# A ViT tower with a selective scan and 64 experts: merged projections, a deeper decay ring, and B spread on the unit matrix in image one

### Which function is being tuned?

```python
h = patches(x) @ W + b                                   # 192 tokens x 192
xc, z = split(layernorm(h) @ in_proj_w.T)                # 384 channels each
xs = silu(conv4(xc) + conv_b)
dtp, B, C = split(xs @ x_proj_w.T, [12, 12 + 64])
dt = softplus(dtp @ dt_proj_w.T + dt_proj_b)
A = -exp(A_log)                                          # 384 x 64
for t:  s = exp(dt[t] * A) * s + dt[t] * B[t] * xs[t];  y[t] = (s * C[t]).sum()
h = layernorm(2 * h + ((y + xs * D) * silu(z)) @ out_proj_w.T)
rw = top8(softmax(h @ router_w.T)), normalised
h = layernorm(h + sum_e rw[:, e] * ((silu(h @ wg[e]) * (h @ wu[e])) @ wd[e]))
```

### What does the change do?

- `x_proj` gives C and dt's input in one product of 76 columns instead of two; they are copied out as one tile `cd`, whose last row of ones takes dt's bias into the product. B for the late tokens is made by two products of 32 states each, so that one copy takes all of B.
- The softplus pieces of channel chunks 1 and 2 become one piece (for images two to four); the tail copy of `xs` goes.
- The ring of decays has seven places instead of three; decays are written up to three steps ahead instead of two.
- An expert pair has one tile, `hm`, through tanh, both products and the weighting, in a ring of eight; before, it had four tiles in rings of six.
- In image one (`unit_scaled`) the columns of B scale the unit matrix (128 columns), and `spread` is a product of u with that scaled matrix; in the other images it stays a transpose of the scaled u (384 columns).
- The slots of all pieces beside the steps are new, with slots of their own for the front of the second image, and the steps of the expert pairs are new.

```diff
-DA = 3
+DA = 7
+LEAD = 3
+GROW = 2
-MR = 6
+MR = 8
-MOE_STEPS = (19, 20, 22, 24, 25, 27, 28, 30, 31, 35, 36, 37, 38, 39, 40, 41,
-             43, 44, 45, 46, 48, 49, 50, 52, 53, 54, 56, 58, 59, 61, 62, 63)
-MOE_LAST = 29
+MOE_STEPS = (19, 20, 22, 23, 25, 26, 27, 29, 29, 34, 35, 36, 37, 38, 39, 40, 41, 42, 43, 44, 47, 47, 49, 50, 52, 54, 56,
+             58, 59, 60, 62, 63)
+MOE_LAST = (19, 20, 20, 21, 21, 22, 23, 23, 25, 26, 27, 28, 29, 30, 32, 33, 33, 34, 34, 35, 37, 38, 38, 40, 41, 41, 42,
+            43, 44, 44, 46, 47)
+PE_AT = dict(y01=3, y2=5, out_proj=16, h1T=20, router=22, wT=28, embed0=34, embed1=26, hnT=42, in0=45, in1=45, in2=52,
+             in3=40, in4=57, in5=57, x_proj=62, b_proj=63, dt0=64, dt12=70, uT01=85, uT2=87)
+PE_EARLY = dict(embed0=10, embed1=10, hnT=21, in0=22, in1=22, in2=30, in3=30, in4=39, in5=41, x_proj=47, b_proj=49, dt0=53,
+                dt12=56, uT01=77, uT2=80)
...
+def unit_scaled(G):
+
+    return G < GROUPS
...
+def decays_before(v):
+
+    return min(v + LEAD, v + 2 + v // GROW, NB * STEPS - 1) + 1
...
+        def scaled(G, j, late):
+            if unit_scaled(G):
+                return dT[:, G % DT, j, 0:128], idn[:, 0:128]
+            return dT[:, G % DT, j, :], uT[:, G // GROUPS % 2, late, :]
...
-                    mm = pe.matmul(pF[0:R, 0:T], xpw[:, c, 0:R], xs[:, p, c, 0:T], start=(c == 0), stop=(c == 2))
+                    mm = pe.matmul(pF[0:N + R, 0:T], xpw[:, c, 0:N + R], xs[:, p, c, 0:T], start=(c == 0), stop=(c == 2))
...
             def spread(v, e):
...
+                if G == 0:
+                    pe.wait_ge(s["uT_copied"], c + 1)
                 if at >= XS:
                     pe.wait_ge(s["scan_done"], at - XS + 1)
                 o, ch = pX[at % XS], slice(c * 128, (c + 1) * 128)
+                if unit_scaled(G):
+                    for a in range(2):
+                        pe.matmul(o[:, a * T:a * T + TA], uT[:, 0, 0, ch], dT[:, slot, 2 * e + a, 0:128], start=True,
+                                  stop=True, skip_group_check=True)
+                    pe.matmul(pair(o)[:, :, TA:T], uT[:, 0, 1, ch], dT[:, slot, 4 + e, 0:128], start=True, stop=True,
+                              skip_group_check=True).then_inc(s["x_made"], 1)
+                    return
...
-            def scale_u(G, e, ch):
+            def scale_u(G, e):
...
-                    act.activation(dT[:, G % DT, 2 * e + a, ch], uT[:, b % 2, 0, ch], ACT.Copy,
-                                   scale=bt[:, b % 2, n:n + 1]).then_inc(s["dT_act"], 1)
+                    n = a * N // 2 + g * 2 + e
+                    to, at = scaled(G, 2 * e + a, 0)
+                    act.activation(to, at, ACT.Copy, scale=bt[:, b % 2, n:n + 1]).then_inc(s["dT_act"], 1)
...
-                act.activation(gth[:, kk % MR, :], gate_bank(mb, k)[:, 0:T], ACT.Tanh, scale=0.5).then_inc(s["g_tanh"], 1)
+                    act.wait_ge(s["dn_done"], kk - MR + 1)
+                act.activation(hm[:, kk % MR, :], gate_bank(mb, k)[:, 0:T], ACT.Tanh, scale=0.5).then_inc(s["g_tanh"], 1)
...
-                    if v + 2 < NB * STEPS:
-                        decay(v + 2)
+                    for x in range(max(2, decays_before(v - 1)) if v > 0 else 2, decays_before(v)):
+                        decay(x)
...
-                for c in range(NC):
-                    at = (70, 70, SLOTS + 1)[c] if b == 0 else 73 + 4 * c
+                for c0, c1 in ((0, 1), (1, 2), (2, 3)) if b == 0 else ((0, 1), (1, 3)):
```

More of the change, by code:

```diff
@@ L44 @@
 EARLY = 2
-MOE_FIRST = 19
-MOE_STEPS = (19, 20, 22, 24, 25, 27, 28, 30, 31, 35, 36, 37, 38, 39, 40, 41,
-             43, 44, 45, 46, 48, 49, 50, 52, 53, 54, 56, 58, 59, 61, 62, 63)
-MOE_LAST = 29
+MOE_STEPS = (19, 20, 22, 23, 25, 26, 27, 29, 29, 34, 35, 36, 37, 38, 39, 40, 41, 42, 43, 44, 47, 47, 49, 50, 52, 54, 56,
[6 more added lines that the diff above has]
+                dt12=56, uT01=77, uT2=80)
+ACT_AT = dict(y01=2, y2=3, h1=21, h1T=19, lexp=25, rwT=30, out=40, hn=40, hnT=43, z0=52, conv=57, z12=56, x_proj=65,
+              dt0=67, dt12=70, uT01=86, uT2=90)
+ACT_EARLY = dict(hn=18, hnT=22, z0=35, conv=41, z12=49, x_proj=47, dt0=55, dt12=59, uT01=81, uT2=84)
+DVE_AT = dict(y01=5, y2=6, res=18, h1=17, logit=24, top=19, route=26, sum=36, out=36, h=38, hn=35, conv01=49, conv2=56,
+              z0=53, xs=60, z12=62, poly0=72, poly12=79)
+DVE_EARLY = dict(h=12, hn=15, conv01=28, conv2=38, z0=39, xs=45, z12=49, poly0=62, poly12=72)
+POOL_AT = dict(h1=18, hn=38, out=35)
+POOL_EARLY = dict(hn=14)
+SP_AT = dict(x=17, rw=21, out=39, c=70)
+SP_EARLY = dict(x=9, c=48)
 def log1p_coefficients():
@@ L71, with spread_before, pool_spread_before, at_pe @@
 LAST_DOWN = {moe_step(mb, PAIRS - 1) + 1: mb for mb in range(NB - 1)}
[L74 to L81, removed]
+def spread_before(G, e):
+    return 5 * G + (3, 5)[e]
+def pool_spread_before(G):
+    return G + 1
+def unit_scaled(G):
+    return G < GROUPS
+def at_pe(b):
+    return PE_EARLY if b == 1 else PE_AT
+def at_act(b):
+    return ACT_EARLY if b == 1 else ACT_AT
+def at_dve(b):
+    return DVE_EARLY if b == 1 else DVE_AT
+def at_pool(b):
+    return POOL_EARLY if b == 1 else POOL_AT
+def at_sp(b):
+    return SP_EARLY if b == 1 else SP_AT
+def decays_before(v):
+    return min(v + LEAD, v + 2 + v // GROW, NB * STEPS - 1) + 1
 class Background:
@@ L395, in front @@
                     keep_clock(pX[1], 3)
-                yield 45
+                yield at_pe(b)["in0"]
                 weights_wait(pe, b, "w_in_proj")
                 pe.wait_ge(s["hnT_ready"], 2 * b + 2)
-                in_proj(pF, 0)
-                yield 51
+                yield from in_proj(b, pF, 0)
+                yield at_pe(b)["in2"]
                 if b > 0:
                     pe.wait_ge(s["conv_ready"], 3 * b + 2)
-                in_proj(front_bank(b, pG[0]), 1)
-                yield 57
+                yield from in_proj(b, front_bank(b, pG[0]), 1)
+                yield at_pe(b)["in4"]
                 if b > 0:
@@ L407, in front @@
                     pe.wait_ge(s["gate_ready"], 3 * b + 1)
-                in_proj(front_bank(b, pM), 2)
-                yield 62
+                yield from in_proj(b, front_bank(b, pM), 2)
+                yield at_pe(b)["x_proj"]
                 if b == 0:
@@ L426, in front @@
                 for c in range(NC):
-                    pe.matmul(o[:, 384:448], xs[:, p, c, 0:TA], xpw[:, c, R:R + N], start=(c == 0), stop=(c == 2))
-                for c in range(NC):
[L429 to L433, removed]
+                    pe.matmul(o[:, 384:448], xs[:, p, c, 0:TA], xpw[:, c, N + R:], start=(c == 0), stop=(c == 2))
+                for r in range(2):
+                    states = slice(N + R + r * N // 2, N + R + (r + 1) * N // 2)
+                    for c in range(NC):
+                        mm = pe.matmul(o[r * 64:r * 64 + 64, 448:480], xs[:, p, c, TA:], xpw[:, c, states],
+                                       start=(c == 0), stop=(c == 2))
                 mm.then_inc(s["xp_done"], 1)
                 if b > 0:
-                    yield 66
-                    pe.wait_ge(s["bt_ready"], 3 * b + 3)
+                    yield at_pe(b)["dt0"]
+                    pe.wait_ge(s["bt_ready"], b + 1)
                     dt_proj(b, (0,))
-                    yield 69
+                    yield at_pe(b)["dt12"]
                     dt_proj(b, (1, 2))
@@ L451, in dt_proj @@
                     o = front_bank(b, pYa)[:, 0:T] if c == 0 else pF[:, (c - 1) * T:c * T]
[L452 removed]
+                    mm = pe.matmul(o, dtw[N:N + R + 1, c * 128:(c + 1) * 128], cd[N:N + R + 1, :], start=True, stop=True)
                 mm.then_inc(s["dtp_done"], 1)
@@ L643, in _ @@
                         gate_up(mb, k, 1)
-                    if b > 0 and st in (3, 5):
-                        back_y(b - 1, (0, 1) if st == 3 else (2,))
+                    if b > 0 and st == PE_AT["y01"]:
+                        back_y(b - 1, (0, 1))
+                    if b > 0 and st == PE_AT["y2"]:
+                        back_y(b - 1, (2,))
                     if v == 0:
@@ L695, in front @@
                 else:
-                    yield 55
+                    yield at_act(b)["z0"]
                     z_tanh_0(b)
-                    yield 59
+                    yield at_act(b)["conv"]
                     conv_tanh(b)
-                    yield 62
+                    yield at_act(b)["z12"]
                     z_tanh_12(b)
-                yield 66
+                yield at_act(b)["x_proj"] if b else SLOTS - 2
                 act.wait_ge(s["xp_done"], 2 * b + (1 if b == 0 else 2))
-                act.activation(dtr[:, :], pF[0:R, 0:T], ACT.Copy, scale=0.5).then_inc(s["dtr_ready"], 1)
+                if b == 0:
+                    act.wait_ge(s["ones_set"], 1)
+                else:
+                    act.wait_ge(s["c_out"], 16 * b)
@@ L705, in front @@
```

(86 more changed lines are left out.)

186 lines of the change are left out of this document (89 added, 97 removed).

### What did one profiled run look like?

How to read it: one execution, slowest core, us unless ns; L and a number is a source line. 1 busy time by engine, 2 the same in 40 slices (tenths; PEclk the granted TensorE clock), 3 DMA queues, 4 the chain that set the end, 5 groups by cost and what they waited for, 6 DMA issues and landing times. The chain is left out here.

```text
span 744.1 us, 14159 instructions
## 1 busy us (share of the span) xinstructions
PE 650.8 (87%) x4436; PEld 595.2 (80%) x4436; DVE 531.0 (71%) x994; ACT 520.5 (70%) x1368; POOL 513.3 (69%) x439
## 2 busy tenths in 40 slices
PE   8857768767969898899998899799998999998996
PEld 8645557556758787789997788699987999998996
DVE  2768767797878767978797767977796686844332
ACT  2689987979899658588888668688886686812111
POOL 0069967669888666688889666688887887842232
PEclk9869998878999999999999999999999999999999
DMA  8222110112105342444435342344344554413771
GB/s 222 87 75 65 43 57 30 46 43 75 43 25 145 75 138 67 118 137 143 120 100 151 102 117 86 117 132 143 103 124 133 173 157 150 117 55 104 210 207 56
DMA packets 51105, 79.84 MB, mean 107 GB/s; under 512 B 7340, under 2 KB 26232, under 8 KB 51032
## 3 DMA queue, kind: packets, MB, share of 16 engines
q1 hardware_dynamic: 49696, 78.59, 36.4%
q10 hardware_dynamic: 1336, 0.35, 0.3%
HBM read 77.93 MB, written 0.98 MB: 106 GB/s over the span
## 5 line engine op out<-in xcount | busy, mean ns | idle before, releaser
L1156 POOL TENSOR_TENSOR hc<-hs,cb 128x768 f32<-128x768 f32 x192 | 349.5, 1826 | 119.8 <-issue 59.2
L1028 DVE TENSOR_TENSOR_SCAN hs<-da,pX 128x384 f32<-128x384 f32 x384 | 352.6, 944 | 82.8 <-PE pX L533 59.8
L803 ACT ACTIVATE da<-dt,aneg 128x191 f32<-128x191 f32 x768 | 283.7, 444 | 75.0 <-DVE hs L1028 74.1
L531 PE MATMUL pX<-idn,dT 128*128 128x128 f32 x768 | 158.3, 289 | 54.2 <-DVE hs L1028 38.7
L587 PE MATMUL pG<-h1T,gu_w 96*128 96x192 f32 x864 | 176.5, 330 | 0.0
L531 PEld LDWEIGHTS pX<-idn,dT 128*128 128x128 f32 x768 | 95.4, 146 | 96.6 <-issue 56.7
L814 ACT ACTIVATE dT<-uT,bt 128x384 f32<-128x384 f32 (+1 forms) x264 | 144.2, 596 | 0.2
L587 PEld LDWEIGHTS pG<-h1T,gu_w 96*128 96x128 f32 x864 | 139.0, 193 | 0.6 <-issue 0.6
L547 PE MATMUL pYa<-idn,hc 128*128 128x128 f32 x512 | 106.2, 291 | 4.6 <-ACT yT L826 3.8
L599 PE MATMUL pM<-dn_w,hm 128*96 128x192 f32 x512 | 103.5, 327 | 6.5 <-issue 6.5
L533 PE MATMUL pX<-idn,dT 128*128 128x128 f32 x384 | 108.3, 282 | 0.0
(11 more groups left out here) (174 smaller groups left out, 586.2 us busy)
## 6 DMA issues: line engine op xcount, KB each, us to landing
gu_w<-wgu SPq DMA_DIRECT2D x128, 192.0 KB, 3.6
cb<-c_dram SPq DMA_DIRECT2D x64, 384.0 KB, 3.8
dn_w<-wd SPq DMA_DIRECT2D x128, 96.0 KB, 2.0
rwb<-rw_dram SPq DMA_DIRECT2D x64, 192.0 KB, 3.7
xb<-x SPq DMA_DIRECT2D x4, 192.0 KB, 3.2
inw<-in_w SPq DMA_DIRECT2D x1, 576.0 KB, 5.2
out<-outb SPq DMA_DIRECT2D x4, 144.0 KB, 3.6
outw<-out_w SPq DMA_DIRECT2D x1, 288.0 KB, 8.4
```

The source lines that it names most:

```text
L531: pe.matmul(o[:, a * T:a * T + TA], dT[:, slot, 2 * e + a, ch], idn[:, 0:128], start=True, stop=True, is_transpose=True, skip_group_check= ...
L803: act.activation(da[:, v % DA, a * T + 1:(a + 1) * T], dt[:, b % 2, c, 1:T], ACT.Exp, scale=aneg[:, c, n:n + 1]).then_inc(s["da_ready"], 1)
L1028: dve.tensor_tensor_scan(hs[:, v % HS, at], da[:, v % DA, at], pX[(2 * v + e) % XS][:, 0:2 * T], 0.0, ALU.mult, ALU.add).then_inc(s["scan_ ...
L1156: pool.tensor_tensor(hc[:, v % HC].rearrange("p e t a -> p e a t"), hs[:, v % HS].rearrange("p (e a t) -> p e a t", e=2, a=2), cb[:, G % C ...
```

### What were the times without the change?

| | before |
|---|---|
| median of 3 runs | 751.08 us (750.41 to 753.16) |
| profiled execution, its time | 745.98 us |
| its span | 744.1 us |
| TensorE matmul busy | 650.8 us, 87% |
| TensorE weight load busy | 595.2 us, 80% |
| VectorE busy | 531.0 us, 71% |
| ScalarE busy | 520.5 us, 70% |
| GpSimd busy | 513.3 us, 69% |
| mean granted TensorE clock | 0.956 |

### What was predicted before the run?

It took ScalarE to bound image one and TensorE to lead from 170 us and be nearly full from 500 us. 751 us less 12 in image one and 9 from 170 to 500 us gave 730 us, range 712 to 752.

### Faster or slower?

The kernel now needs 5.6% less time.

The changed kernel takes 710.27 us (709.18 to 710.81), before 752.12 us in the same rounds: ratio 0.944 [0.942, 0.947], 41.9 us faster. The profiled execution of after has a span of 708.3 us and a time of 710.16 us. That of before (745.98 us) was shorter than all its timed runs, so the two traces differ by 35.8 us only.

A forecast was written before the change was run, and what follows sets the result against it.

The forecast's parts named there:

- The ring: Decay ring of seven: decays run ahead of late scans; ScalarE's 29.8 us of waiting for the scan is not on the path by itself.
- The side work: 170 to 500 us: merged x_proj and softplus pieces and finer slots return 9 of the 38 us that TensorE idles.
- Image one: 35 to 170 us, read as bound by ScalarE: 120 to 125 us instead of 135, 12 us off.
- ScalarE's saving: Image one: scalings on 128 instead of 384 columns take 22 us off ScalarE, leaving about 95 us.
- TensorE's added 39 us: Image one: spreading by products adds six instructions per step, 39 us in all, part of it falling into gaps.
- The end: From 500 us on, TensorE nearly full: this stage keeps its time.
- The strongest rival: Added spread instructions cost 0.21 to 0.28 us each; image one held to 165 us, kernel about 772 us; slower had chance 0.12.

### Why was the prediction right in direction and wrong in place and size?

**The main cause.** The change is faster because ScalarE, which takes its work in order, no longer stands still in front of the scans' next inputs in images two and three; 27.5 of the 35.8 us between the two traces lie there. Its decays waited 55.6 us for scans in these images before and 0 us after, and the scans' wait for their spread fell from 35.2 to 12.7 us. Two parts do most of it, and were put into the kernel before one after the other. The kernel before with the ring of seven decays (and one tile per expert pair, which makes the room for it) took 734.7 us, 15.0 us less. With the merged x_proj on top, and the small edits that go with it, it took 721.0 us, another 13.7 us less. The unit matrix and the earlier gates of image one made it 717.8 us (the intervals overlap), the merged softplus 718.4 us (no difference; without the merged x_proj it had brought 7.1 us), and the new slots for the side pieces 710.3 us, 8.1 us less. Which of the slots brings that was not tried. Undone singly in the changed kernel, the ring costs 7.6 us, the slots 8.1 us, C and the copies of x_proj apart 6.9 us, and the unit matrix 2.2 us, which is less than the 3 us by which the kernel before itself moved between the rounds. The parts overlap: the ring is worth 15.0 us in the old kernel and 7.6 us in the new one.

**The ring: here the prediction failed first.** It said that ScalarE's waiting for the scan (29.8 us in 200 us) is "not on the path by itself", since the wait of the scan for its spread was what counted. With that wait removed in the old kernel (and one tile per expert pair, for whose tiles nothing had waited) the time fell by 15.0 us. A ScalarE that waits for a scan also begins every later piece late: the scalings for the spread, the copies of x_proj, the expert's tanh. So the scan's wait for the spread was in part the same delay, seen from the next engine: it fell from 35.2 to 27.6 us over images two and three in that kernel, and these two images got 11.9 us shorter. With a ring of three put back in the changed kernel ScalarE waited 24.1 us for scans again, the scans waited 25.1 us for their spread instead of 12.7 us, and two steps at the head of image two took 5.5 and 4.1 us instead of 2.1 and 3.1 us.

**The side work: the second step that failed.** The prediction put merged x_proj, merged softplus and slots into one term and let it return 9 of the 38 us that TensorE idles in images two and three. TensorE's idle time there fell by 19.6 us (37.9 to 18.3), and its busy time by another 8.0 us (287.4 to 279.4) with about as many instructions (2,011 and 2,026). The busy time had been read as fixed work; the granted clock, 0.97 and 0.99 in the two images before and 0.99 and 1.00 after, has a part in its fall that is not separated. The term had to be read at one place, where dt's input waited for C's product. In the kernel before, ScalarE stood there for 2.8 us per image; with the ring of seven it came earlier and stood for 5.49 us, and with C in the product of dt's input for 2.81 us; its copies there went from 0.96 to 0.36 us. The eight steps around it (33 to 40 of an image) went from 33.7 us, both before and with the ring, to about 30 us. Merged softplus, which stood in the same term, added nothing to that.

**Image one: both costs seen, the balance wrong.** Forecast were 12 us from the scaled unit matrix, by reading the image as bound by ScalarE. Image one got 4.1 us shorter, and not by the unit matrix: with transposes put back from its second group on, image one took 132.3 us instead of 134.5 us, and images one and two together the same to 0.1 us. ScalarE's saving was estimated at 22 us and its busy time fell by 16.3 us, 13.1 us of it by the unit matrix (103.7 us busy with products, 116.8 us with transposes): a third of the columns takes 0.39 us instead of 0.61 us, not half. TensorE's added 39 us were sized well: at the end of the image one spread holds it for 0.73 us with products and for 0.35 us with transposes, which makes 36 us for the 96 spreads, an estimate from these two rows. Its busy time rose by only 18.2 us, while its granted clock rose from 0.86 to 0.96. But the forecast's own 98 and 39 us make 137 us for TensorE, above the 120 to 125 us that it then gave to the image. What decides is the step with hardly any side work: 2.1 us with products, TensorE having no gap, and 1.8 us with transposes. With products the first 16 steps of the image took 45.5 us and with transposes 51.2 us; the last eight took 16.9 and 14.5 us. What the unit matrix gains early it gives back.

**The end.** Expected to keep its time, as TensorE was read as nearly full from 500 us on (160.9 of 165.0 us up to 665 us, which holds); image four got 3.9 us shorter and what follows the last scan 1.8 us longer. Close to the forecast.

**The strongest rival** (772 us: each added spread instruction costs 0.21 to 0.28 us, and TensorE holds image one at 165 us) did not come about: image one took 134.5 us, and six instructions of a spread took 0.73 us together, 0.12 us each.

In sum, 710.3 us lies just under the low end of the range, 712 us; images two and three had been given 9 us and brought 27.5 us, image one 12 us and brought 4.1 us. The two errors offset each other in part, and that brings the time so near to the range.

### What carries over to other kernels?

When several engines work in order beside a chain, a wait of an engine that is not the busiest can still be the one to remove: look what stands behind it in the same queue, not only at the share of busy time. A deeper ring between such engines is worth most where side pieces make the steps uneven, and a product that two consumers need in turn is best made so that the first consumer does not wait for the second one's part. A wait that is removed can come back at the next place: here ScalarE, freed of waiting for scans, stood 5.49 instead of 2.8 us for C's product until that was moved as well. Before moving work from one engine to another, compare the step with nothing beside it on both; here 1.8 us became 2.1 us.

### What was not expected of the hardware?

The product that makes u (128x192, both inputs in SBUF) took 0.36 us each before; in the changed kernel its mean is 0.88 us, because at its new place it meets a running GpSimd product. The timeline of after shows it (start, us, instruction): the two pieces of u begin at 428.79 us and take 1.71 us together, while GpSimd has one product until about 429.76 us and the next until 430.42 us.

```profile
427.94 1.82 POOL L1219 TENSOR_TENSOR hc<-hs,cb 128x768 f32<-128x768 f32 x1 [0.92 <-DVE hs L1086]
...
428.79 1.71 DVE L1044 SCALAR_TENSOR_TENSOR u<-dt,xs 128x192 f32<-128x192 f32 x2
429.72 0.70 POOL L1230 TENSOR_TENSOR hm<-hm,rwb 128x192 f32<-128x192 f32 x1
430.43 0.94 DVE L1086 TENSOR_TENSOR_SCAN hs<-da,pX 128x384 f32<-128x384 f32 x1
```

In the kernel before the same pair of the same image ran with GpSimd between two products:

```profile
461.67 0.59 POOL L1169 TENSOR_TENSOR hm<-hm,rwb 128x192 f32<-128x192 f32 x1
461.88 0.33 DVE L980 TENSOR_TENSOR dt<-pF,vmax 128x192 f32<-128x192 f32 x1
462.24 0.49 DVE L986 SCALAR_TENSOR_TENSOR u<-dt,xs 128x192 f32<-128x192 f32 x2
```

The Trainium skill, page "SBUF — State Buffer", section "Who interferes with whom", says that a VectorE instruction with two SBUF inputs contends with a GpSimd instruction that reads SBUF. This trace agrees: 1.71 us against 0.49 us for the same two instructions, where GpSimd had begun first. The product beside it that has one input in PSUM (`dt`, 0.35 us here, 0.33 us there) is not stretched. All u pieces together went from 6.9 us (4.3 + 2.6) to 11.9 us (5.3 + 2.9 + 2.1 + 1.6). The softplus pieces ahead of them went from 43.1 to 38.4 us (sums of their groups), so VectorE's total for both stayed the same.

Where u begins first it is GpSimd that waits. In the kernel before, another pair of u met a scaling of `dT` by GpSimd, which reads SBUF too:

```profile
470.91 0.49 DVE L986 SCALAR_TENSOR_TENSOR u<-dt,xs 128x192 f32<-128x192 f32 x2
...
470.95 1.48 POOL L1146 TENSOR_SCALAR dT<-uT,bt 128x384 f32<-128x384 f32 x1
```

u took its usual 0.49 us and the scaling 1.48 us; of the 63 scalings of this shape 60 took 1.23 to 1.26 us, and the other three, 1.41 and twice 1.48 us, are those that met a u.
